# Image values by transfers, two later convolutions and six banks for the last expert units

### What does this kernel compute?

```python
h = concat([conv(x) + conv_b + pos, clip(round(table[x_txt] * 1024), -127, 126) / 1024], axis=1)
q, k, v = (heads(layernorm(h) @ W.T + b) for W, b in ((Wq, bq), (Wk, bk), (Wv, bv)))   # 12 heads of 16
h = h + softmax(q @ k.T / 4 + chebyshev_bias) @ v
y = layernorm(h)
gates = top2_normalised(sigmoid(y @ router_w + routing_bias))                        # 3 routed experts
h = h + shared(y) + sum(gates[e] * expert[e](y) for e in range(3))                   # silu(y @ gate) * (y @ up) @ down
```

### Which lines change?

- Image values: the product `values_all` for the next group runs after gate and up step 17 (for the first group after convolution 3). ScalarE copies its result in another order of columns, and SyncE stores it to memory and reads it back into `v_img`. The selection products, VectorE's copies of their result and the table `pick` are gone.
- The text values of batches 0 and 1 are computed after score steps 9 and 10.
- Six units (before: four) run in the middle stage and two (before: four) in the second pass.
- Convolutions 6 and 7 run in the middle stage of the first group. The store of the images comes after the maxima in SyncE's program.
- The last 20 units use six banks in place of two.

```diff
-        CONV_BANK = [4, 5, 0, 1, 2, 3, 4, 5]
-        V_BANK = [6, 4, 6, 4]
+        CONV_BANK = [4, 5, 0, 1, 2, 3, 2, 3]
+        CONVS_EARLY = 5
+        V_BANK = [6, 7, 6, 7]
...
-        WITH_VALUES = FIRST + 4
-        SLOT = [1, 3, 5, 10]
+        WITH_VALUES = FIRST + 6
+        SLOT = [3, 10]
+
+        TAIL_BANKS = [6, 7, 3, 4, 2, 5]
...
             elif tail:
-                bank = 2 + v % 2
+                bank = TAIL_BANKS[u % 6]
...
+            def spread_image_values(n):
+
+                v_all_done.wait(sp, n)
+                if n:
+                    v_img_in.wait(sp, n - 1)
+                for b in range(NB):
+                    sp.dma_start(v_d[:, :, b], v_all[IMG * b:IMG * (b + 1)].rearrange("s (q c) -> s q c", q=4)
+                                 ).then_inc(v_stored.handle, 16)
+                v_stored.wait(sp, n)
+                for q in range(4):
+                    sp.dma_start(v_img[32 * q:32 * q + IMG, :, :, 32 * q:32 * q + HD].rearrange("s b t d -> s (b t) d"),
+                                 v_d[:, q].rearrange("s b (t d) -> s (b t) d", d=HD)).then_inc(v_img_in.handle, 16)
...
             exchange_first()
+            spread_image_values(0)
             load_late_weights()
             sp.dma_start(w_down[:], a["w_down"]).then_inc(down_loaded, 16)
-            store_images()
 
             def group(g, first=False, left=2):
 
                 load_neg_max(g)
+                if first:
+                    store_images()
...
                     exchange(g + 1)
+                    spread_image_values(g + 1)
...
                 values(g, [2, 3])
                 if first:
+                    for n in range(CONVS_EARLY + 1, G):
+                        keep_image(n)
                     for i in range(4, 8):
                         high_weights(i)
...
-                if u >= 2:
-                    comb_done.wait(pe, n, u if WITH_VALUES <= u < E * T - 2 and not tail else u - 1)
+                if tail and u in (2, 4):
+                    hid_done.wait(pe, n, 2 * EC - 2 if u == 2 else 2 * EC - 1)
+                if tail and u >= 6:
+                    comb_done.wait(pe, n, u - 5)
+                if u >= 2 and not tail:
+                    comb_done.wait(pe, n, u if u == E * T - 3 and not tail else u - 1)
...
-            for n in range(1, G):
+            for n in range(1, CONVS_EARLY + 1):
                 conv(n)
+                if n == 3:
+                    values_all(0)
...
-                    if first and s == 10:
-                        pe.wait_ge(w_split, 2)
-                    if not first and s == 10:
-                        comb_done.wait(pe, g - 1, FIRST)
-                    if s == 10:
-                        values_all(g)
-                values(g, 0)
-                max_img.wait(pe, g, 3)
-                values(g, 1)
+                    if s >= 9 and s < 11:
+                        if not first:
+                            comb_done.wait(pe, g - 1, s)
+                        values(g, s - 9)
...
-                pick_img_values(g)
-                for i in range(4):
+                for i in range(WITH_VALUES - FIRST):
                     if i < 2:
                         values(g, i + 2)
-                    if i == 3:
-                        v_img_done.wait(pe, g)
+                    if first and i < 2:
+                        conv(CONVS_EARLY + 1 + i)
                     if not first:
                         down(g - 1, FIRST + i)
                 v_txt_done.wait(pe, g)
+                v_img_in.wait(pe, g)
...
+                    if what == "vals" and left:
+                        values_all(g + 1)
```

More of the change, by code:

```diff
@@ L117, in build @@
         v_img = sb("v_img", [P, NB, QUADS, P])
-        pick = sb("pick", [P, NB, 32])
         mx = sb("mx", [P, P])
@@ L146, in build @@
             flat[:, 2 * WPIECE * i:2 * WPIECE * i + n_patch] for i in (4, 5, 6, 7)]
-        image_of = [None, img_in[0:IMGS]] + [h2[0:IMGS, i] for i in range(T)] + [xn2_flat[0:IMGS, 0:D]]
+        image_of = [None, img_in[0:IMGS]] + [h2[0:IMGS, i] for i in range(T)] + [sg[0:IMGS, 0, 0:D]]
         w_loaded = [sem(f"w_loaded{i}") for i in range(8)]
@@ L173, in build @@
         x1i_done = count("x1i_done", 1)
-        v_img_mm, v_img_done = count("v_img_mm", 1), count("v_img_done", 4)
+        v_stored, v_img_in = count("v_stored", 16 * NB), count("v_img_in", 16 * 4)
         s1_txt, max_txt = count("s1_txt", NB * QUADS), count("max_txt", NB * QUADS)
@@ L188, in build @@
         nm_d = nc.dram_tensor("neg_max_scratch", (2, NB, HEADS, S), BF16).ap()
+        v_d = nc.dram_tensor("image_values_scratch", (IMG, 4, NB, QUADS * HD), F32).ap()
         img_d = nc.dram_tensor("img_scratch", (G, IMGS, D), F32).ap()
@@ L207, in between @@
                     7: [("x2", 3)], 8: [("x2", 4)], 9: [("qk", 0), ("qk", 1)], 10: [("qk", 2), ("qk", 3)],
-                    11: [("qk", 4), ("qk", 5)], 13: [("router", 0)], 15: [("logits", 0), ("gates", 0)]}.get(j, [])
+                    11: [("qk", 4), ("qk", 5)], 13: [("router", 0)], 15: [("logits", 0), ("gates", 0)], 17: [("vals", 0)]}.get(j, [])
         def among_maxima(s):
@@ L226, in build @@
         FIRST = 2 * T
-        WITH_VALUES = FIRST + 4
-        SLOT = [1, 3, 5, 10]
+        WITH_VALUES = FIRST + 6
+        SLOT = [3, 10]
+        TAIL_BANKS = [6, 7, 3, 4, 2, 5]
         def unit(u, tail=False):
             v = u % FIRST
-            if u < FIRST:
+            if u < FIRST and not tail:
                 bank = 6 + v % 2
             elif tail:
-                bank = 2 + v % 2
+                bank = TAIL_BANKS[u % 6]
             else:
-                bank = [2, 3, 2, 7, 7, 7, 7, 7, 0, 1][v]
+                bank = [2, 3, 2, 3, 4, 2, 7, 7, 0, 1][v]
             if u < FIRST:
@@ L389, in _ @@
             sp.dma_start(r_bias[:], a["r_bias"]).then_inc(late_loaded, 16)
-            sp.dma_start(pick[:], a["pick"]).then_inc(late_loaded, 16)
             for n in range(1, G):
@@ L461, in _ @@
             low_parts(0)
-            pool.wait_ge(late_loaded, 16 * 3)
+            pool.wait_ge(late_loaded, 16 * 2)
             def low_weights(i):
@@ L602, in img_values @@
                 added.wait(act, g, 0)
+                if g:
+                    v_stored.wait(act, g - 1)
                 v_mm.wait(act, g, 1)
-                nc.scalar.activation(v_all, ps[0:IMGS, 7, 0:D], ACT.Copy).then_inc(v_all_done.handle, 1)
+                nc.scalar.activation(v_all.rearrange("p (q t d) -> p q t d", q=4, d=HD),
+                                     ps[0:IMGS, 7, 0:D].rearrange("p (t q d) -> p q t d", q=4, d=HD), ACT.Copy).then_inc(v_all_done.handle, 1)
             def group(g, first=False, left=1):
@@ L608, in group @@
                 if first:
-                    for n in range(1, G):
+                    img_values(0)
+                    for n in range(1, CONVS_EARLY + 1):
                         keep_image(n)
-                img_values(g)
                 if first:
@@ L624, in group @@
                     act.wait_ge(w_split, 4)
-                    act.wait_ge(img_stored, 32)
                 for s in range(NB * QUADS + 2):
@@ L636, in group @@
                         twice(g + 1, t)
+                if first:
+                    act.wait_ge(img_stored, 32)
                 for j in range(2 * EC):
@@ L646, in group @@
                             copy_logits(g)
+                        if what == "vals" and left:
+                            img_values(g + 1)
                         if what == "x1" and left:
@@ L728, in split_qk @@
                                        ALU.add, ALU.subtract).then_inc(qk_sub.handle, 1)
-            def values(g):
-                v_img_mm.wait(dve, g)
-                for i in range(4):
[L734 to L737, removed]
             def maxima_txt(g, s):
@@ L767, in add_ctx @@
                 ct_done.wait(dve, g, t + 1)
+                if t == 0:
+                    v_stored.wait(dve, g)
                 v.reciprocal(rsum[:], c[:, :, HD]).then_inc(ct_recip.handle, 1)
@@ L905, in _ @@
                 low_weights(i)
-            dve.wait_ge(late_loaded, 16 * 3)
+            dve.wait_ge(late_loaded, 16 * 2)
             def group(g, first=False, left=1):
+                if g == 1:
+                    dve.wait_ge(img_stored, 32)
                 if not first:
@@ L921, in group @@
                 neg_low(g)
-                values(g)
-                for i in range(4):
+                for i in range(WITH_VALUES - FIRST):
                     if left and i == 2:
@@ L960, in group @@
                     dve.wait_ge(w_split_late, 1)
-                    dve.wait_ge(img_stored, 32)
                 for s in range(NB * QUADS + 1):
@@ L1001, in conv @@
                 pe.wait_ge(patches_in[n], 16)
[L1002 to L1005, removed]
                 for c in range(KCONV):
@@ L1031, in values_all @@
                 x1i_done.wait(pe, g)
+                if g == 0:
```

(28 more changed lines are left out.)

### What does the profiler show before the change?

One profiled execution on the slowest core, in us unless ns is written; L12 is line 12 of the kernel. 1 busy time (PEld: TensorE's weight loads), 2 busy tenths in 40 slices (PEclk: granted clock), 3 DMA queues, 4 the chain that ended last, 5 costly groups with the idle time before them and its releaser, 6 DMA issues.

```text
span 769.5 us, 17106 instructions
## 1 busy us (share of the span) xinstructions
PE 738.8 (96%) x6548; PEld 653.3 (85%) x6548; DVE 496.3 (65%) x1503; ACT 314.4 (41%) x722; POOL 129.6 (17%) x178
## 2 busy tenths in 40 slices
PE   3888999999999999999999999999999999999998
PEld 1675799879998899878998799878998699987987
DVE  6556854778376863869467773868547783748433
ACT  2416552264423563155522553145621645235320
POOL 2234220310121220310202110301203102101000
PEclk9788999999999999999999999999999999999999
DMA  7780022100400022000311004000221004000000
GB/s 232 201 290 8 2 83 72 30 22 6 154 16 15 25 64 92 23 8 26 119 37 29 24 17 141 21 10 27 82 73 26 20 9 154 1 5 27 1 1 24
DMA packets 37932, 42.68 MB, mean 55 GB/s; under 512 B 9287, under 2 KB 34967, under 8 KB 37661
## 3 DMA queue, kind: packets, MB, share of 16 engines
q1 hardware_dynamic: 35403, 37.46, 16.0%
q0 software_dynamic: 1536, 3.15, 1.5%
q10 hardware_dynamic: 912, 0.98, 0.4%
HBM read 13.25 MB, written 4.73 MB: 23 GB/s over the span
## 4 chain that ended last, share of the span: by engine, by line
PE 84%; DVE 9%; issue 2%; DMA 2%; ACT 1%; POOL 1%; ACTq 0%; SPq 0%; DVEq 0%; POOLq 0%
PE ps L997 41%; PE ps L1190 20%; PE ps L1055 4%; PE ps L1098 3%; PE ps L1112 3%; PE ps L1063 3%; PE ps L1119 2%; PE ps L1007 2%; PE ps L1014 2%; PE ps L1129 1%; DVE stats L694 1%; DVE h L776 1%; DVE ctx_n L770 1%; PE ps L1046 1%; PE ps L1015 1%
## 5 line engine op out<-in xcount | busy, mean ns | idle before, releaser
L997 PE MATMUL ps<-x2t,w_hi 128*128 128x356 f32 (+1 forms) x1152 | 280.4, 309 | 0.0
L997 PE MATMUL ps<-x2t,w_lo 128*128 128x256 f32 (+1 forms) x768 | 223.8, 303 | 0.0
L997 PEld LDWEIGHTS ps<-x2t,w_hi 128*128 128x128 f32 x1152 | 197.3, 188 | 0.2
L1190 PE MATMUL ps<-w_down,hid 128*128 128x192 f32 (+1 forms) x960 | 183.4, 334 | 1.9 <-DVE h L840 1.9
L829 DVE TENSOR_TENSOR hid<-sg,ps 128x256 f32<-128x256 f32 (+1 forms) x192 | 90.9, 473 | 131.5 <-PE ps L997 110.0
L1190 PEld LDWEIGHTS ps<-w_down,hid 128*128 128x128 f32 (+1 forms) x960 | 154.1, 187 | 6.6 <-DVE h L840 2.2
L997 PEld LDWEIGHTS ps<-x2t,w_lo 128*128 128x128 f32 x768 | 144.2, 188 | 0.0
L565 ACT ACTIVATE sg<-ps 128x256 f32<-128x256 f32 (+1 forms) x192 | 81.5, 424 | 123.6 <-PE ps L997 118.6
L743 DVE TENSOR_REDUCE mx<-ps 128x4 f32<-128x612 f32 x96 | 73.8, 785 | 8.8 <-PE ps L1055 8.7
L845 DVE SCALAR_TENSOR_TENSOR h<-ps,rt,h 128x192 f32<-128x192 f32 (+1 forms) x120 | 49.9, 416 | 34.5 <-PE ps L1190 32.4
L534 ACT ACTIVATE hid<-ps 128x459 f32<-128x459 f32 x96 | 53.2, 554 | 31.1 <-PE ps L1098 21.6
(11 more groups left out here) (130 smaller groups left out, 979.5 us busy)
## 6 DMA issues: line engine op xcount, KB each, us to landing
q_stack<-qk_parts SPq DMA_DIRECT2D x48, 160.0 KB, 2.7
k_stack<-qk_parts SPq DMA_DIRECT2D x45, 160.0 KB, 2.8
q_stack<-qk_parts SPq DMA_DIRECT2D x48, 80.0 KB, 2.1
hid<-in_w_split SPq DMA_DIRECT2D x8, 458.0 KB, 6.1
k_stack<-qk_parts SPq DMA_DIRECT2D x42, 80.0 KB, 2.0
out<-h SPq DMA_DIRECT2D x8, 384.0 KB
hid<-in_patches SPq DMA_DIRECT2D x4, 300.0 KB, 9.6
w_down<-in_w_down SPq DMA_DIRECT2D x1, 1152.0 KB, 8.7
```

Source lines behind the costliest of these rows:

```text
L997: ins = mm(out, l, r, start=(i == 0), stop=(i == 4))
L1190: ins = mm(ps[0:n_tok(t), bank, 0:D], hid[:, CH * e + c, tok_cols(t)], w_down[:, CH * e + c], start=(c == 0), stop=(c == CH - 1))
```

### How long did it take before?

| what | value |
|---|---|
| median of 3 runs | 769.5 us (768.91 to 769.96) |
| profiled execution, its own time | 771.31 us |
| profiled execution, span | 769.5 us |
| granted TensorE clock, mean | 0.98 |
| TensorE busy | 738.8 us (96%) |
| VectorE, ScalarE, GpSimd busy | 65%, 41%, 17% |
| first and second exponential of a step, mean | 554 and 427 ns |
| maxima of one score step, mean | 785 ns |
| load of the down weights | 1152 KB, 8.7 us from issue to landing |

### What happened to the run time?

Change in run time: +0.83%.

| | before | after |
|---|---|---|
| median of 4 runs | 769.48 us (768.91 to 769.96) | 777.07 us (774.54 to 778.38) |
| profiled execution, its own time | 771.31 us | 776.08 us |
| profiled execution, span | 769.5 us | 774.1 us |
| TensorE busy | 738.8 us (96%) | 726.8 us (94%) |

The ratio is 1.0083 (95% interval 1.0063 to 1.0104): the changed kernel is slower, although TensorE has 12 us less to do. The two profiled executions differ by 4.6 us in their spans, less than the medians do (7.6 us); the profiles are used for where the time went. In the two later sessions the kernel before took 771.2 us (median of 28 executions, 768.67 to 772.21 us; a 29th of 2415 us is left out) and 770.9 us (13 executions, 769.24 to 773.24 us), 1.7 and 1.4 us more than here.

What follows compares the result with a forecast made beforehand. The prediction took TensorE, busy for 96% of the span, to bound the kernel. It summed 769.5 + 6.4 (first group) - 0.5 (steady groups) - 2.2 (end) = 773.2 us, range 767.0 to 777.0 us.

Steps and rivals of the forecast that it cites:

- The first group, +6.4 us: First group: the maxima are stored 4.3 us later and land 2 us later, so the second score pass starts near 71 us.
- the 1.6 MB that the forecast put ahead of the store: SyncE's queue, first group: late weights and down weights ahead of the stored maxima, estimated to delay their landing by 2 us.
- The transpose may come a microsecond earlier, near 57.6 us.: First group: with two convolutions moved behind it, the transpose of the maxima may come a microsecond earlier, near 57.6 us.
- Two convolutions of 2 us each: First group, behind the transpose: with two value products of 0.6 us each, these convolutions end near 63 us.
- The steady groups, -0.5 us in all: Seven steady groups: nearly 0.7 us of saved products returns as image values, 0.4 us becomes new idle time; about nothing gained.
- The end, -2.2 us: Last units: six banks remove the 1.9 us wait and a little of the 1.08 us for each of 18 units.
- The strongest way to the other side: First group costs only +3 us as weights do not delay the maxima; each steady group keeps 0.5 us: 766.8 us.

### Why was the prediction right in its direction and, narrowly, in its range, and where it missed?

The forecast was 773.2 us, 3.7 us more than before, within 767 to 777 us. Measured were 777.07 us against 769.48 us at first (ratio 1.0083), and 774.42 us in a second timing (ratio 1.0057). The first median lies 0.07 us above the range; 1.0083 times the 769.5 us forecast from is 775.9 us, inside it, and so is the second timing. The sum came nearer to the 4.6 us of the profiles than its terms did, and that is luck: the first group was forecast 3.6 us too small, while the gain from there to the last units (1.0 us) and the one of the end (1.7 us) were forecast too small as well.

The main cause is the order of SyncE's program in the first group. Convolutions 6 and 7 were put behind the transpose of the maxima; SyncE waits for them before it sends weight pieces 6 and 7, then sends the down weights, and only then stores the maxima, which had been ready since 60.4 us; the store was issued at 67.16 us. TensorE waited 8.52 us for the stored maxima, before 3.53 us, and began the second pass at 74.73 us instead of 64.74 us. With only the convolutions put back ahead of the scores the kernel took 767.0 us, and the second pass began at 65.47 us. With the convolutions left behind the transpose but the maxima sent first, it took 767.81 us, and the wait was 0.74 us. Both are faster than the kernel before (ratios 0.9961 and 0.9969). So the rest of the change is a gain, and the queue's order turned it into a loss.

Point by point:

- *The first group, +6.4 us.* The mechanism was right, the size was not: the profile shows +10.0 us, of which the store's later issue is 7.5 us (4.3 forecast), and the longer step from store to read 2.5 us (2 forecast, an estimate without a working). The down weights were issued at 66.62 us and landed 6.0 us later, and the read was issued at 72.91 us, 0.3 us behind that. With the down weights alone sent after the maxima the step from store to read fell to 3.24 us, against 6.02 us in the changed kernel on the same chip, and the time fell by 2.9 us. So of the 1.6 MB that the forecast put ahead of the store only the down weights cost this step anything: with the weight pieces still ahead it was as short as before (3.29 us). The Trainium skill, page "DMA: Bandwidth & Descriptors", section "Queues, rings and completion order", states that each DMA engine takes the descriptors of one ring in order; by that rule a small store behind 1152 KB of one queue waits, and these two runs agree.
- *"The transpose may come a microsecond earlier, near 57.6 us."* This step failed. The transpose of the maxima came at 59.31 us, 0.7 us later than the 58.58 us of before, so 1.7 us of the later issue were left out. Two convolutions less in front started the scores only 0.4 us earlier (46.00 us, after 2.33 us of waiting for the transfers into `k_stack`), and the text values, now between the last score steps, kept VectorE waiting for the scores behind them, 0.73 and 0.84 us (before one such wait of 0.31 us). This is read from the traces; no run moves the text values alone. TensorE before, then VectorE in the changed kernel:

```profile
58.58 0.29 PE L1237 MATMUL ps<-ident,mx 128*128 128x128 f32 x1
```

```profile
56.18 0.80 DVE L760 TENSOR_REDUCE mx<-ps 128x4 f32<-128x612 f32 x1 [0.73 <-PE ps L1064]
57.82 0.80 DVE L760 TENSOR_REDUCE mx<-ps 128x4 f32<-128x612 f32 x1 [0.84 <-PE ps L1064]
```

- *Two convolutions of 2 us each.* In the first profile the first took 3.17 us, the second 2.12 us. The table by stretches shows the granted clock (the number behind POOL), first of the kernel before, then of the changed one:

```profile
58.00:64.00 6.00, 3.21 (x50) 2.86 (x49) 2.95 (x8) 3.90 (x8) 1.49 (x1) 1.00 0.03 6
```

```profile
58.00:64.00 6.00, 4.99 (x35) 4.55 (x23) 2.18 (x5) 0.60 (x2) 0.00 (x0) 0.61 0.01 3
```

  0.61 of full speed is a mix of the levels of 1.2 and 2.4 GHz. In the second timing's profile the granted clock was 1.00 from 58 to 64 us; it had been lower earlier, 0.57 from 46 to 58 us, where the first profile has 0.77. Both convolutions took 2.11 us there, the stretch from the transpose to the end of the second convolution 5.27 us instead of 6.91 us, and the second pass began at 72.98 us. So about 1.6 us of the 10 was the clock of one execution; why the lower level came earlier in one execution than in the other stays open.
- *The steady groups, -0.5 us in all.* From the first group's second pass to the last units the kernel gained 1.5 us: the seven steady groups gave -2.6 us, 0.4 us each, and the rest of the first group, which now computes the image values for the second, took 1.0 us more. The term was too small, but the reasoning held: the wait for the first exponentials is 0.3 us (0.4 forecast), and TensorE, whose image values are gone from among the last scores and whose text values stand there instead, waits 1.2 us for VectorE's last maxima. That is why 12 us less of work moved so little: the waits ahead of the transposes are 9.5 us in all, those for the first exponentials 2.4 us, and the one for the stored maxima is 5.0 us longer.
- *The end, -2.2 us.* It was undersized: 19.66 us instead of 23.53 us, -3.9 us. The wait of 1.9 us went as forecast, but the units' own time, forecast to give 0.3 us, gave 2.0 us: a unit takes 0.98 us instead of 1.08 us, as it may start once VectorE has read the unit six before it, and not two before it. The kernel before with the six banks alone also shows 19.66 us; timed, that kernel gained 0.2 to 0.4% (768.2 us, against 771.2 us for the kernel before in that session).
- *The strongest way to the other side* (the weights do not hold up the maxima, and the later issue costs 3 us): the down weights did hold them up, by 2.5 to 2.8 us, and the later issue alone cost 5.5 to 7.5 us.

The first timing shows 3 us more than the difference of the profiles. Part of that is which executions were profiled: the one before, at 771.31 us, lay above all four timed ones, and the one after, at 776.08 us, 1.0 us below its median. Open is why the kernel before was 1.4 to 1.7 us faster in that session than later, and the changed kernel 2.7 us slower; only the second timing, +0.57%, is near the 4.6 us of the traces.

### What carries over to other kernels?

When work is moved between stages, look up who waits for its end: an engine that runs its program in order, here the one that issues the transfers, then holds up everything behind that wait, however ready it is. Short stores on the path belong ahead of large transfers in a queue, and idle time that ends with such a store is filled without loss only by work that the store does not stand behind. Filling such a wait does not move its end: what counts is when the chain of store and read begins. More banks in a last stretch that no other work covers pay at once: TensorE ran 20 units without a wait.

### What did the runs show of the hardware?

A store of 24 KB and two of 2.3 KB, issued 0.5 us after a transfer of 1152 KB on the same queue, took 2.8 us longer until the read could be issued (6.02 us instead of 3.24 us). One convolution of twelve recorded products took 2.11, 3.17 or 4.05 us in different executions of nearly the same code; the granted clock from 58 to 64 us was 1.00, 0.61 and 0.50 there. Moving the image values through memory, with 22,391 packets under 512 bytes where there had been 9,287, cost the steady groups nothing that shows: with all the changes together they were 2.6 us shorter (611.8 us instead of 614.4 us). No run timed these transfers alone.
